# One exponential for four heads, with one signal each for scores and probabilities, in the rounds of layer 1

## The diff under test

`PARTS` gives the number of exponentials of a round, two in layer 0 and one in layer 1. In layer 1, ScalarE takes the exponential of all four heads in one instruction, ahead of the pieces of the even half round, and none ahead of those of the odd one. TensorE signals `scores_full` once, after the mask matmul of the fourth head, and ScalarE `probs_made` once; what waits for these counts is changed to match. The matmuls, their order and the plan stay as they are, and so does layer 0.

```diff
--- before.py
+++ after.py
@@ -46,6 +46,7 @@
 FAR = -1e30
 ROUNDS = GROUPS * NT
 WARM = 24
+PARTS = (2, 1)
 
 LAG = dict(prepare=0, rounds=1, gather=2, experts=3)
 
@@ -234,7 +235,7 @@
 
         COUNTS = dict(
             weights=dict(weights_split=(1,), ternary_made=(1,), gain_flag_made=(1,)),
-            rounds=dict(scores_full=(32, 32), probs_made=(32, 32), values_added=(16, 16),
+            rounds=dict(scores_full=(32, 16), probs_made=(32, 16), values_added=(16, 16),
                         heads_copied=(4, 4)),
             prepare=dict(x_loaded=(16, 16), att_normed=(1, 1), resid_kept=(1, 1), key_made=(1, 0),
                          query_made=(1, 0), qk_made=(0, 1), hi_made=(2, 2), squares_made=(2, 0), lo_made=(2, 0), k_written=(48, 48),
@@ -372,7 +373,7 @@
                                 sp.wait_ge(sems["lo_made"], at("lo_made", i, 1))
                             sp.dma_start(part_rows(k_rows, K_PARTS.index(LO)), klo[:]).then_inc(sems["k_written"], 16)
                             if i and slots[i - 1]["rounds"] is not None:
-                                sp.wait_ge(sems["scores_full"], at("scores_full", i - 1, 2 * ROUNDS))
+                                sp.wait_ge(sems["scores_full"], at("scores_full", i - 1, PARTS[slots[i - 1]["rounds"]] * ROUNDS))
                             if numbers[i] == 0:
                                 sp.wait_ge(pads_placed, 32)
                             sp.wait_ge(sems["k_written"], at("k_written", i, 48))
@@ -473,13 +474,16 @@
                     A = nc.scalar.activation
 
                     def exponentials(i, layer, j, half):
+                        if half >= PARTS[layer]:
+                            return
                         q0 = (j % NT) * P if layer else 0
                         if j >= 3:
                             act.wait_ge(sems["values_added"], at("values_added", i, j - 2))
                         elif i and slots[i - 1]["rounds"] is not None:
                             act.wait_ge(sems["values_added"], at("values_added", i - 1, ROUNDS))
-                        act.wait_ge(sems["scores_full"], at("scores_full", i, 2 * j + half + 1))
-                        A(prob[:, j % 3, 2 * half:2 * half + 2, q0:SEQ], ps[:, 2 * half:2 * half + 2, q0:SEQ], ACT.Exp,
+                        act.wait_ge(sems["scores_full"], at("scores_full", i, PARTS[layer] * j + half + 1))
+                        hs = slice(2 * half, 2 * half + GH // PARTS[layer])
+                        A(prob[:, j % 3, hs, q0:SEQ], ps[:, hs, q0:SEQ], ACT.Exp,
                           scale=SCORE_SCALE[layer]).then_inc(sems["probs_made"], 1)
 
                     def turn_norm(i):
@@ -1062,9 +1066,10 @@
                         q0 = kb * P if layer else 0
                         for half in range(2):
                             if j:
-                                pe.wait_ge(sems["probs_made"], at("probs_made", i, 2 * (j - 1) + half + 1))
+                                pe.wait_ge(sems["probs_made"],
+                                           at("probs_made", i, PARTS[layer] * (j - 1) + min(half + 1, PARTS[layer])))
                             elif i and slots[i - 1]["rounds"] is not None:
-                                pe.wait_ge(sems["probs_made"], at("probs_made", i - 1, 2 * ROUNDS))
+                                pe.wait_ge(sems["probs_made"], at("probs_made", i - 1, PARTS[slots[i - 1]["rounds"]] * ROUNDS))
                             for hh in (2 * half, 2 * half + 1):
                                 head = slice(32 * hh, 32 * hh + 32)
                                 last = mm(ps[:, hh, q0:SEQ], k_st[head, own, g, kb * P:(kb + 1) * P],
@@ -1074,13 +1079,12 @@
                         if layer:
                             for hh in range(GH):
                                 last = mm(ps[:, hh, q0:q0 + P], future[:], identb[:], start=False, stop=True)
-                                if hh % 2:
-                                    last.then_inc(sems["scores_full"], 1)
+                            last.then_inc(sems["scores_full"], 1)
 
                     def values(i, layer, j):
                         g, kb = divmod(j, NT)
                         q0 = kb * P if layer else 0
-                        pe.wait_ge(sems["probs_made"], at("probs_made", i, 2 * j + 2))
+                        pe.wait_ge(sems["probs_made"], at("probs_made", i, PARTS[layer] * (j + 1)))
                         if kb == 0 and g:
                             pe.wait_ge(sems["heads_copied"], at("heads_copied", i, g))
                         elif kb == 0 and i and slots[i - 1]["rounds"] is not None:
```

## What the kernel has to compute

```python
# _L1_attn_ref, after the projection, rms_norm and rotary embedding of q and k
rep = NUM_HEADS // NUM_KV_HEADS                      # 16 // 4
kr = jnp.repeat(k, rep, axis=2)
vr = jnp.repeat(v, rep, axis=2)
scale = 1.0 / jnp.sqrt(jnp.asarray(head_dim, q.dtype))   # head_dim = 8
scores = jnp.einsum('bqhd,bkhd->bhqk', q, kr) * scale
causal = jnp.tril(jnp.ones((seqlen, seqlen), dtype=bool))
scores = jnp.where(causal[None, None], scores, jnp.asarray(-jnp.inf, scores.dtype))
probs = jax.nn.softmax(scores, axis=-1)
y = jnp.einsum('bhqk,bkhd->bqhd', probs, vr).reshape(bsz, seqlen, dim)
return ternary_linear(rms_norm(y), w_proj)
...
x = x + _L0_attn_ref(_layernorm(x, axis=-1), ...)
x = x + _L0_ffn_ref(_layernorm(x, axis=-1), ...)
x = x + _L1_attn_ref(_layernorm(x, axis=-1), ...)
x = x + _L1_ffn_ref(_layernorm(x, axis=-1), ...)
```

## Where the time went without the edit

| | |
|---|---|
| time, median of 3 runs | 1022.67 us (1019.36 to 1023.46) |
| time of the profiled execution | 1019.74 us |
| its span | 1017.8 us |
| TensorE (PE) busy | 884.5 us, 87% |
| VectorE (DVE) busy | 698.1 us, 69% |
| ScalarE (ACT) busy | 566.7 us, 56% |
| exponentials (L482) | 512 instructions, 422.0 us |
| TensorE's granted clock, mean | 0.971 |

### One profiled run, no edit

The page is one execution under the profiler, slowest core; times in us unless marked ns, Lnnn a source line. Parts: engine busy times, 40 slices in busy tenths (PEclk is TensorE's granted clock), DMA queues, the critical chain, the costliest instruction groups (busy, mean ns, idle before and its releaser), DMA issues. The chain is left out here.

```text
span 1017.8 us, 18136 instructions
## 1 busy us (share of the span) xinstructions
PE 884.5 (87%) x6643; PEld 432.7 (43%) x6651; DVE 698.1 (69%) x2088; ACT 566.7 (56%) x833; POOL 159.3 (16%) x132
## 2 busy tenths in 40 slices
PE   7587889999899998998888988888888889899965
PEld 2122234434334353343454544545454545354543
DVE  4765476676665766658657677677878696867576
ACT  1475866566665765657646345365656555454511
POOL 1100001203112031120211201120212111112110
PEclk8699999999999999999999979999999999999999
DMA  6220222221222122212040501204050504031200
GB/s 238 68 62 22 65 102 83 75 65 38 95 63 78 55 67 94 58 38 83 16 162 1 177 2 57 101 8 150 2 157 1 157 1 124 34 87 60 74 1 23
DMA packets 51735, 72.36 MB, mean 71 GB/s; under 512 B 3284, under 2 KB 49148, under 8 KB 49340
## 3 DMA queue, kind: packets, MB, share of 16 engines
q1 hardware_dynamic: 51356, 69.71, 21.3%
q10 hardware_dynamic: 288, 1.45, 0.4%
HBM read 53.90 MB, written 17.26 MB: 70 GB/s over the span
## 5 line engine op out<-in xcount | busy, mean ns | idle before, releaser
L482 ACT ACTIVATE prob<-ps 128x1024 f32<-128x1024 f32 (+3 forms) x512 | 422.0, 863 | 228.1 <-PE ps L1076 114.8
L1091 PE MATMUL ps<-prob,vals 128*32 128x512 f32 (+3 forms) x2048 | 236.7, 534 | 7.8 <-DVE o_sb L793 6.5
L893 DVE SCALAR_TENSOR_TENSOR work<-work,ps 128x512 f32<-128x512 f32 x136 | 93.4, 687 | 99.2 <-ACT work L537 98.4
L1070 PE MATMUL ps<-q_st,k_st 32*128 32x512 f16 (+3 forms) x1024 | 120.6, 349 | 36.8 <-ACT prob L482 29.1
L537 ACT ACTIVATE work<-ps 128x512 f32<-128x512 f32 x136 | 81.3, 597 | 125.2 <-PE ps L1214 123.5
L1235 PEld LDWEIGHTS ps<-down,work 128*128 128x128 f32 x1088 | 141.3, 194 | 19.2 <-issue 3.0
L1235 PE MATMUL ps<-down,work 128*128 128x128 f32 x1088 | 144.5, 278 | 0.9 <-POOL work L450 0.9
L1212 PE MATMUL ps<-f_hi,up_hi 128*128 128x512 f16 x272 | 105.9, 389 | 21.3 <-DVE x_mix L824 10.4
L450 POOL TENSOR_TENSOR work<-work 128x512 f32<-128x512 f32 x56 | 74.0, 1321 | 313.7 <-DVE work L899 296.4
L1070 PEld LDWEIGHTS ps<-q_st,k_st 32*128 32x128 f16 x1024 | 33.9, 91 | 186.9 <-ACT prob L482 124.6
L450 POOL TENSOR_TENSOR work<-work,gate_cols 128x512 f32<-128x512 f32 x50 | 65.4, 1308 | 265.8 <-DVE work L899 265.8
(11 more groups left out here) (178 smaller groups left out, 934.5 us busy)
## 6 DMA issues: line engine op xcount, KB each, us to landing
k_st<-k_rows SPq DMA_DIRECT2D x16, 512.0 KB, 4.0
q_st<-q_rows SPq DMA_DIRECT2D x16, 512.0 KB, 3.9
work<-g_rows SPq DMA_DIRECT2D x4, 2048.0 KB, 7.7
gate_cols<-g_rows SPq DMA_DIRECT2D x4, 2048.0 KB, 7.6
work<-g_rows SPq DMA_DIRECT2D x4, 1536.0 KB, 6.6
gate_cols<-g_rows SPq DMA_DIRECT2D x3, 1536.0 KB, 6.6
k_rows<-khi SPq DMA_DIRECT2D x32, 128.0 KB, 2.4
q_rows<-qhi SPq DMA_DIRECT2D x32, 128.0 KB, 3.3
```

Source lines behind the costliest of these rows:

```text
L482: A(prob[:, j % 3, 2 * half:2 * half + 2, q0:SEQ], ps[:, 2 * half:2 * half + 2, q0:SEQ], ACT.Exp, scale=SCORE_SCALE[layer]).then_inc(sems[ ...
L893: V.scalar_tensor_tensor(u[:, k % 2, :], th[:, k % 2, :], 1.0, ps[:, AB, :], ALU.add, ALU.mult).then_inc(a_read, 1)
L1070: last = mm(ps[:, hh, q0:SEQ], k_st[head, own, g, kb * P:(kb + 1) * P], q_st[head, own, g, q0:SEQ], start=True, stop=not layer)
L1091: last = mm(ps[32 * hh:32 * hh + 32, OB, q0:SEQ], vh, prob[:, j % 3, hh, q0:SEQ], start=kb == 0, stop=kb == NT - 1)
```

## On the chip

The edit cost 1.3% of the run time.

The changed kernel took 1034.22 us (median of 4 runs, 1027.46 to 1036.1) against 1021.01 us before (4 runs, 1016.65 to 1023.46). The ratio is 1.0134, with an interval of 1.0099 to 1.0169: 13.7 us slower (0.0134 x 1021.01). The profiled execution took 1036.05 us, with a span of 1034.1 us and a mean granted clock of 0.970, against 0.971 before.

What follows compares the result with a forecast made beforehand. TensorE was taken to set the pace in layer 1, with gaps waiting for exponentials. A later start (+4 us, net of joining), moved copies (+4) and shorter score waits (-4) summed to +4 us: 1026.5 us, range 1017 to 1035.

Steps and rivals of the forecast that it cites:

- the lean of the sum: Layer 1 rounds: the forecast's terms summed to +4 us, 1026.5 us, on the slower side.
- the chances of slower and of no change: Whole kernel: slower by over 0.5% had chance 0.42, within 0.5% also 0.42; faster by over 0.5% had 0.16.
- the price of an exponential: ScalarE, layer 1: 22 us saved on paper, but exponentials in a row overlap, so the real gain is about 0.06 us a round.
- the later start: Layer 1: the single exponential waits for four mask matmuls, starting about 0.1 us later; some 60 of 128 rounds, about +4 us.
- moved work: Even half rounds, ScalarE: pieces formerly between the two exponentials come behind the whole one; copies +4 us, shorter score waits -4 us.
- the copy to `yT`: Even half round, ScalarE: TensorE waits about 0.45 us more for it in each of seven or eight batches, within +4 us.
- -4 us: Layer 1 scores: the second exponential no longer stands behind a tanh or copy, shortening some waits, about -4 us.
- some other copies: Even half rounds, ScalarE: further copies said to wait longer like the one to `yT`, together with it +4 us.
- The strongest way to the other side: Layer 1 scores: most of the 15.8 us waits come from held-up second exponentials and go, moved copies find slack; about 1014 us.

## Review

### Why the prediction had the direction right and the size wrong

The changed kernel took 1034.22 us against 1021.01 us, 1.34% or 13.7 us more; the forecast was 1026.5 us, about 4 us more than the 1022.67 us measured then, with 1017 to 1035 us as its range. The time lies inside, at its edge, with some luck: the same ratio on 1022.67 us would give 1036.4 us. The direction was right only as the lean of the sum, for the chances of slower and of no change were equal.

**The main cause is the order of work on ScalarE.** Attention in layer 1 goes in rounds, one for four heads and a block of 128 keys, 16 a sequence (0 to 15); other work of ScalarE stands between them and in them. Ahead of the pieces of an even half round ScalarE now takes the exponential of four heads, where it took that of two. With only this moved, and neither joined nor signalled otherwise, the kernel took 1025.53 us against 1016.95 us, +9.2 us (ratio 1.009, 1.006 to 1.012). In a usual sequence (the third to the seventh of eight) nearly all of it falls in two rounds of sixteen. In round 4 the copies that empty the banks of the q/k/v projection came later, and TensorE waited 1.14 us for them in the changed kernel instead of 0.32 us; in round 12 a tanh came 0.86 us later, and with it the banks of the next expert. With the order alone these two rounds grew by 0.78 and 0.85 us, round 13 gave back 0.26 us, and that makes about 1.4 us in each of the five usual sequences; the first two and the last of the eight lost about 2.2, 1.0 and 1.7 us, falls of the clock aside, in other rounds. Added up over one trace of each kernel this is about 12 us, the upper end of the interval around 9.2 us (6 to 12). When the pairs were joined only in the rounds where no such piece would move, 74 of 128, the loss was 2.8 us (ratio 1.0028, 1.0002 to 1.0054).

**What was right: the price of an exponential.** The forecast said that two exponentials in a row already overlap, so that joining saves 0.06 us a round and not the fixed 0.17 us: a pair of 1024 columns each took 1.94 us, the joined one 1.88 us. Against the kernel with the same order and signals but two exponentials, 62 rounds of the joined one were shorter by 0.05 to 0.08 us. The Trainium skill, "Perfetto Trace Analysis", section "Optimizing Scalar/DVE Operations", gives about 51 ns of busy overhead for a ScalarE instruction on PSUM and says that the latency in the profile is about twice that, as half of it overlaps with the next instruction; this trace agrees on what joining saves, 0.06 us, while the fixed part of a single exponential, 0.17 us, is longer than twice 51 ns.

**What was right: the later start.** The single signal was said to start the exponential about 0.1 us later, leaving 0.05 to 0.1 us net in some 60 rounds, +4 us. With the signals changed alone the kernel took 1023.17 us, +6.7 us (ratio 1.0066), 0.10 to 0.14 us in each of 43 rounds. With the joining against it the changed kernel shows 0.04 to 0.14 us in 46 rounds, 2.8 us in all, while 11 rounds are shorter by as much, 0.8 us. The term was 4 us and is 2 to 3 us; there are fewer such rounds than the 60 that were assumed.

**The step that failed: moved work.** Copies and tanh of the even half rounds now stand behind the whole exponential. This was put at +4 us, mainly for the copy to `yT` (the input of the output projection), and was balanced by -4 us for second exponentials that no longer stand behind a tanh or a copy. Together that made nothing; order alone measured +9.2 us. Three things were wrong in it.

1. The `yT` wait did grow as forecast, from 0.69 to 1.22 us, but rounds 2 and 3 of a usual sequence, where it stands, did not get longer (0.00 to 0.01 us in the third to the fifth). The next wait took it up. In the third sequence, where the `yT` wait grew by the same amount, the expert matmuls behind it waited 1.27 us for `x_mix` before:

```profile
657.36 0.39 PE L1212 MATMUL ps<-f_hi,up_hi 128*128 128x512 f16 x1 [1.27 <-DVE x_mix L824]
```

   and after, 0.75 us:

```profile
663.27 0.39 PE L1216 MATMUL ps<-f_hi,up_hi 128*128 128x512 f16 x1 [0.75 <-DVE x_mix L828]
```

   Over all batches the `yT` waits grew from 4.8 to 7.5 us and the `x_mix` waits fell from 10.4 to 8.4 us. In the sixth sequence round 2 did grow, by 0.78 us, but just as much in the kernel that joined only where nothing moves: in both VectorE waited 1.47 us, not 0.70 us, for the transfer of the last `x_mix` to `out`. In the kernel with the order alone this wait was 0.40 us and the round 0.30 us shorter than before, so that growth is not the copy's.

2. The pieces that did cost time were only named as "some other copies": those in whose banks TensorE starts the next piece at once. Before the change their waits were small, 0.32 us for `vals`, and a small wait that ends with ScalarE's last copy is exactly one with no slack left. The prediction held that the time of an exponential matters only where TensorE waits for one; it mattered most here, where TensorE waited for the copy behind it.

3. The -4 us did not appear. The second exponential in round 4 of the third sequence began late before, at 666.63 us, 3.36 us after the first; but its probabilities are wanted a round later, and the next scores began at 668.05 us without a wait for it. The only gain to be seen is the 0.2 to 0.3 us of round 13.

The strongest way to the other side, 1014 us, supposed that most of the 15.8 us for which the scores waited came from second exponentials held up behind other pieces. With both exponentials put ahead of all these pieces the wait was still 15.7 us in 33 places, so nothing of it is seen to come from there.

The same section of the Trainium skill says: "If Scalar/Vector aren't saturated, but are causing bubbles on other engines, breaking up instructions may allow work to be completed sooner." ScalarE was 56% busy here, and the change went the opposite way. The runs agree on the bubbles, with one refinement: the cut does not help by itself. With the signals of the changed kernel and its exponential cut in two adjacent halves the kernel took 1035.09 us, +19.6 us (ratio 1.0193, 1.0142 to 1.0243); it is the copy placed between the halves that needs the cut.

### What to carry to other kernels

On an engine that is half idle but handles requests in order, the count of instructions is worth little and their order much: before joining two instructions, look at what stands between them and who waits for it. Price a delay by the slack behind it, not by the wait that it lengthens. A copy that frees a bank for the very next matmuls has none, and one followed by a longer wait on another engine has plenty. If instructions are joined at all, join them where nothing stands between them; but even this cost 2.8 us here, with the joined one waiting for the last of its inputs and the next scores for all of it.

### What the runs showed of the hardware

In round 9 of a usual sequence TensorE's granted clock falls in some executions and not in others, whatever the kernel. In the fifth sequence it fell in the profiled executions of the changed kernel and of the one with the order alone, at a cost of 1.67 and 1.66 us, and not in that of the kernel before, whose falls in round 9 were in the third and the sixth. The kernel after, stretch by stretch (us; busy time and instructions of PE, PEld, DVE, ACT, POOL; granted clock; DMA share; GB/s):

```profile
790.00:792.50 2.50, 1.37 (x24) 0.48 (x16) 2.43 (x3) 1.62 (x2) 1.67 (x1) 1.00 0.00 0
792.50:795.00 2.50, 1.78 (x11) 0.89 (x12) 2.43 (x6) 1.54 (x2) 0.11 (x1) 0.72 0.00 0
795.00:797.50 2.50, 2.50 (x12) 1.75 (x10) 1.66 (x3) 1.07 (x2) 0.00 (x0) 0.60 0.00 0
797.50:800.00 2.50, 2.50 (x27) 1.36 (x25) 0.07 (x1) 0.60 (x1) 1.28 (x1) 1.00 0.00 0
```

Just before it fell, TensorE had stood idle for 1.67 us at the scores. That is not enough for a fall: with the signals alone it stood idle for 1.74 us at the same place and the clock stayed at 1.00. What decides it is not shown. A clock of 0.60 over the stretch is close to the lower of its two levels, 1.2 GHz against 2.4. Such falls go with the spread between executions of one kernel: the four runs of the changed kernel had mean clocks of 0.968, 0.970, 0.974 and 0.981 with spans of 1034.1, 1034.1, 1030.4 and 1025.6 us. They do not explain the loss, since the profiled executions before and after had 0.971 and 0.970.

Away from such falls the executions repeat very closely: the same round of two different kernels mostly differed by 0.00 to 0.02 us where the change did not touch it (a round that waits for a transfer could differ by 0.8 us, as shown above). That is why costs of 0.06 us a round could be told apart from round lengths, though the times of whole executions spread by several microseconds.
